# One product per token on half the rows of the array: the scatter product of an expert layer, without the zero blocks in its moving operand

## The chip, the cores and the metric

The kernel runs on one core of a Trainium2 chip. The metric is device time in microseconds (us): the median of the runs of one kernel, all of them on one core. Engines are named as the profile names them: PE is TensorE's matmul, PEld its weight load, DVE VectorE, ACT ScalarE, POOL GpSimd, SP SyncE, which issues the DMAs.

## The reference, cut to what matters

```python
x = L0_attn_x                                   # 2 x 2048 x 256
xn = _layernorm(x)
x = x + attn(xn) + ffn(xn)

# ffn: 8 heads, each picks 8 of 4096 experts for a token
q = (rmsnorm(xn) @ w_q.T).reshape(b, t, H, 2, DK)
sim1 = einsum('bthd,hkd->bthk', q[..., 0, :], keys[:, :, 0, :])
sim2 = einsum('bthd,hkd->bthk', q[..., 1, :], keys[:, :, 1, :])
...                                             # top 8 of each, top 8 of the 64 sums: fs, fi
wd = expert_down[fi]
wu = expert_up[fi]
hidden = gelu(einsum('btd,bthkd->bthk', xn, wd), approximate=False)
hidden = hidden * relu(fs)
return einsum('bthk,bthkd->btd', hidden, wu)
```

A token thus picks 64 experts out of 4096, each with a weight. Attention is over windows of 128 tokens with 16 heads of 64 and 16 extra keys.

## The kernel before

The 4096 tokens are 16 blocks (NI) of 256 tokens (two windows of 128). The kernel has two stages, each a block of engine programs with a loop over the 16 blocks.

**Stage 1** does layernorm, attention and the choice of the experts. It writes the attention output, the normalised tokens and a small table to memory; the table holds, for every token, its 64 picks as a row number, a column number and a weight. Inside it, `qk` computes scores. It starts with two mask products on all 128 rows (line 928) and then issues its head products, which contract over 64 dimensions: heads with even and odd number lie on rows 0 to 63 and 64 to 127 and write to different PSUM banks (line 934).

**Stage 2** gathers nothing. For a block it multiplies all 4096 experts with all 256 tokens, `dps` (`split3`, lines 256 to 258), applies Gelu on ACT into one of two sets of slots in `early` (line 1159), multiplies with a dense matrix c of weights that is zero but for the 64 picks of each token (DVE, `times_c`, line 1251), and multiplies with the second expert matrix into `ups` (`up`, line 1322).

The matrix c is made on PE by one-hot products. An expert is a pair (row of 128, column of 32). For one token, `left` is 1 where a pick has this row number (picks x 128) and `right` is the weight where a pick has this column number (picks x 32); their product over the 64 picks is the token's 128 x 32 block of c. The weight is kept as two f16 parts (s = 0, 1), which are summed in PSUM. As a token has only 64 picks, two tokens share the 128 rows: rows 0 to 63 are the picks of token q of the first half of the window, rows 64 to 127 those of token q of the second half. So that their sums don't mix, `right` has 64 columns with zeros outside two blocks: columns 0 to 31 hold the weights of the upper rows alone, columns 32 to 63 those of the lower rows. The zeros come from `hmask` through `wpart` (line 1198).

A piece (`c_piece`, line 1309) is 8 such pairs of tokens, 2 products each: 16 products, every one with its own load of 128x128 bf16 weights (`left`) and 64 moving columns of f16. A block has 16 pieces (NP). The piece n writes the PSUM bank `cps[n % 3]`; before it PE waits for `mul_done` of the piece that used that bank three pieces ago, and for `u_ready` at every fourth piece, as one build of `left` and `right` serves four. The vector engine builds them in four steps (`left` line 1214, `onehot` line 1222, `right` in two halves, line 1231) placed between its calls of `times_c`: the builds 0 and 1 of a block stand ahead of its first `times_c`, the others after numbers 3 to 6 and 7 to 10.

The order on PE is written out by hand. In a block, after the 16 groups of `dps`, each of the pieces 0 to 7 is followed by four chunks of `up` for the previous block's second window; then comes piece 8, then eight times four chunks of `up` for this block's first window with the pieces 9 to 15 between. Each chunk is an f32 product of 128x128 weights and 256 columns, recorded as two instructions of PE. The very first block has no previous one, so its pieces 0 to 8 follow each other without `up`.

PSUM in stage 2: two `dps` banks, three `cps` banks, two `ups` banks, each of 2 KB per partition, one left free. At the start of stage 2 the `cps` and `ups` banks also serve in turn (`turn`) for 16 transposes of the first expert matrix. SP loads the table of the next block after `p_w`, which the last instruction of `prepare` (lines 1189 to 1198) signals.

Of the kernel before, what the change touches and what calls it, by code (L numbers as in the profile page):

```python
# [32 lines left out]
P = 128  # L33
# [7 lines left out]
def attention_experts(nc, x, gamma, w_qkv, w_out, pm_k, pm_v, w_q, keys, expert_down, expert_up, norm_w, out):  # L41
# [23 lines left out]
    with ExitStack() as whole:  # L65
# [969 lines left out]
        with ExitStack() as ctx:  # L1035
# [18 lines left out]
            hmask = sb("hmask", [P, 2], F32)  # L1054
            left = [sb(f"left{n}", [P, UQ, P], BF16) for n in range(2)]
            onehot = sb("onehot", [P, UQ, LO], F16)
            right = [sb(f"right{n}", [P, UQ, 2, 2, LO], F16) for n in range(2)]
# [3 lines left out]
            wpart = sb("wpart", [P, W, NC, 2, 2, 2], F16)  # L1061
# [5 lines left out]
            cps = [ps(f"cps{n}", [P, PC, 2, LO]) for n in range(3)]  # L1067
# [23 lines left out]
            turn = [c[:].rearrange("p q e c -> p (q e c)") for c in cps] + [b[:] for b in ups]  # L1091
# [43 lines left out]
            @block.gpsimd  # L1135
            def _(pool):
                pool.iota(iota[:], pattern=[[1, P]], base=0, channel_multiplier=0,
                          allow_small_or_imprecise_dtypes=True).then_inc(c_iotab, 1)
                pool.memset(hmask[:], 1.0).then_inc(c_iotab, 1)
                pool.wait_ge(c_iotab, 2)  # L1140

                pool.affine_select(out=hmask[:, 0:1], in_=hmask[:, 0:1], compare_op=ALU.is_ge, fill=0.0, base=63,
                                   pattern=[[0, 1]], channel_multiplier=-1).then_inc(c_iotab, 1)
                pool.affine_select(out=hmask[:, 1:2], in_=hmask[:, 1:2], compare_op=ALU.is_ge, fill=0.0, base=-64,
                                   pattern=[[0, 1]], channel_multiplier=1).then_inc(c_iotab, 1)
# [24 lines left out]
            def _(dve):  # L1170
# [9 lines left out]
                dve.wait_ge(c_iotab, 4)  # L1180

                def prepare(i, first):
# [13 lines left out]
                    for half in range(2):  # L1196
                        for s in range(2):
                            last = dve.tensor_scalar(out=wpart[:, :, :, s, half],  # L1198
                                                     in0=part[:, s].unsqueeze(3).broadcast_to([P, W, NC, 2]),
                                                     scalar1=hmask[:, half:half + 1], scalar2=None, op0=ALU.mult)  # L1200
                    last.then_inc(p_w, 1)

                def build(i, u, first):
# [23 lines left out]
                    def right_rows(s):  # L1227
                        dve.wait_ge(u_one, NUN * i + u + 1)
                        qs = slice(q0 + s * UQ // 2, q0 + (s + 1) * UQ // 2)
                        hs = slice(s * UQ // 2, (s + 1) * UQ // 2)  # L1230
                        ins = dve.tensor_tensor(  # L1231
                            out=right[u % 2][:, hs].rearrange("p q s e (c d) -> p q (s e) c d", d=2),
                            in0=onehot[:, hs].rearrange("p q (c d) -> p q c d", d=2).unsqueeze(2).broadcast_to(
                                [P, UQ // 2, 4, LO // 2, 2]),
                            in1=wpart[:, w, qs].rearrange("p q s e d -> p q (s e) d").unsqueeze(3).broadcast_to(
                                [P, UQ // 2, 4, LO // 2, 2]), op=ALU.mult)
                        if s == 1:
                            ins.then_inc(u_ready, 1)
# [3 lines left out]
                def times_c(i, par, n):  # L1242
# [6 lines left out]
                    for half in range(2):  # L1249
                        gv = tok[:, :, half, q0:q0 + PC]  # L1250
                        last = dve.tensor_tensor(out=gv, in0=cps[n % 3][:, :, half].rearrange("p q c -> p c q"),  # L1251
# [36 lines left out]
            def _(pe):  # L1288
# [11 lines left out]
                def c_piece(i, n, first):  # L1300
# [3 lines left out]
                    if n >= 3 or not first:  # L1304
                        pe.wait_ge(mul_done, NP * i + n - 2)
                    u, pc = n // 4, n % 4
                    for q in range(PC):
                        for s in range(2):
                            last = pe.matmul(cps[n % 3][:, q], left[u % 2][:, pc * PC + q],  # L1309
                                             right[u % 2][:, pc * PC + q, s], start=(s == 0), stop=(s == 1))  # L1310
# [68 lines left out]
```

## Time and profile before

| | |
|---|---|
| median of 3 runs (lowest, highest) | 1937.69 us (1937.23, 1938.15) |
| the profiled execution | 1939.46 us |
| its span, first to last instruction | 1937.7 us |
| mean granted TensorE clock | 0.989 of full speed |
| stage 1, stage 2 (span) | 0 to about 952 us, 954 to 1937.7 us |
| instructions on PE, all of them with a weight load | 15932 |

The page gives, for each engine, the busy time and its share of the span; for each group of instructions the line, the engine, the tiles, the shapes, the count, busy time, mean duration, and the idle time of the engine ahead of it with what ended it. The timeline lists instructions in order of their start; neighbours of the same line are merged, with their count behind an x, and the second number is then the time from the first start to the last end. An instruction of PE overlaps the next: its duration includes its way through the array, so the rate is read from starts and not from durations.

### The profile page before, as it was taken

The page shows a single profiled execution, that of the slowest core. Times are in us where ns is not written, and L with a number is a line of the kernel's source. Part 1 is how long each engine was busy: PE and PEld are TensorE (multiplying, and loading weights), DVE is VectorE, ACT ScalarE, POOL GpSimd, SP SyncE. Part 2 cuts the span into 40 slices and gives each one's busy share as a digit, 9 for nine tenths or more (in the row PEclk, how much of TensorE's full clock was granted, in tenths as well). Part 3 has the DMA queues.
Part 4 walks back from the last instruction along what each step waited for, and adds up shares of the span by engine and source line. Part 5 has one row for each costly group of instructions (what it writes and reads, how often), then busy time and mean ns, then how long its engine had stood idle before and what let it go on. Part 6 is the DMA issues. An engine that isn't in the chain of part 4 may idle for free.

```text
span 1937.7 us, 43165 instructions
## 1 busy us (share of the span) xinstructions
PE 1855.9 (96%) x15932; PEld 1655.1 (85%) x15932; DVE 1369.2 (71%) x4660; ACT 620.2 (32%) x1750; POOL 79.2 (4%) x207
## 2 busy tenths in 40 slices
PE   4999999999999999999489999999999999999999
PEld 4888888888888888888389998998989989899898
DVE  4388888888988888889866556564565655656554
ACT  2554454555544544555211111011111111111110
POOL 1000000000000000000000000000000000000000
PEclk9999999999999999999699999999999999999999
DMA  5000000000000000002200000000000000000000
GB/s 169 19 22 29 31 31 29 31 23 26 18 29 31 31 29 31 31 24 99 117 17 10 24 27 28 26 22 8 27 28 27 22 7 27 28 25 24 8 27 12
DMA packets 42720, 61.64 MB, mean 32 GB/s; under 512 B 5232, under 2 KB 38000, under 8 KB 42096
## 3 DMA queue, kind: packets, MB, share of 16 engines
q1 hardware_dynamic: 42608, 59.92, 9.3%
q8 instruction: 98, 1.61, 0.3%
q14 instruction: 14, 0.11, 0.0%
HBM read 39.78 MB, written 20.12 MB: 31 GB/s over the span
## 4 chain that ended last, share of the span: by engine, by line
PE 49%; issue 1%; DVE 1%; ACT 0%; DVEq 0%
PE ups L1322 24%; PE dps L256 6%; PE dps L258 6%; PE dps L257 6%; PE cps L1309 6%; PE cps L1297 0%; DVE early L1251 0%; PE ups L1297 0%; DVE right L1231 0%; DVE left L1214 0%; ACT early L1159 0%; DVE onehot L1222 0%; DVE res L1260 0%; DVEq L1259 0%
## 5 line engine op out<-in xcount | busy, mean ns | idle before, releaser
L1322 PE MATMUL ups<-upw,early 128*128 128x256 f32 x2048 | 504.9, 390 | 0.0
L1251 DVE TENSOR_TENSOR early<-cps,early 128x256 f32<-128x256 f32 x512 | 192.8, 419 | 364.4 <-PE cps L1309 191.6
L1322 PEld LDWEIGHTS ups<-upw,early 128*128 128x128 f32 x2048 | 371.1, 191 | 40.4
L1159 ACT ACTIVATE early<-dps 128x512 f32<-128x512 f32 x256 | 153.2, 598 | 766.5 <-PE dps L258 766.5
L256 PE MATMUL dps<-zb,wd_l 128*128 128x256 f32 x1024 | 289.5, 283 | 15.6 <-issue 15.6
L257 PE MATMUL dps<-zb,wd_h 128*128 128x256 f32 x1024 | 286.3, 280 | 0.0
L258 PE MATMUL dps<-zb,wd_h 128*128 128x256 f32 x1024 | 286.2, 280 | 0.0
L454 ACT ACTIVATE prob<-sim,negmax 128x144 f32<-128x144 f32 x512 | 188.5, 387 | 68.7 <-DVE negmax L690 68.7
L256 PEld LDWEIGHTS dps<-zb,wd_l 128*128 128x128 f32 x1024 | 193.1, 189 | 19.5 <-issue 19.3
L257 PEld LDWEIGHTS dps<-zb,wd_h 128*128 128x128 f32 x1024 | 193.1, 189 | 0.2
L258 PEld LDWEIGHTS dps<-zb,wd_h 128*128 128x128 f32 x1024 | 193.1, 189 | 0.0
L1309 PEld LDWEIGHTS cps<-right,left 128*128 128x128 bf16 x4096 | 152.9, 98 | 40.9 <-DVE right L1231 3.7
L1309 PE MATMUL cps<-right,left 128*128 128x64 f16 x4096 | 161.5, 193 | 6.0 <-DVE right L1231 3.6
L1231 DVE TENSOR_TENSOR right<-onehot,wpart 128x2048 f16<-128x2048 f16 x128 | 153.3, 1218 | 1.1
L256 PE MATMUL aux<-zhl,wqkv_l 128*128 128x256 f32 x512 | 148.1, 289 | 1.7 <-DVE zhl L545 1.0
L1214 DVE TENSOR_TENSOR left<-ids,iota 128x4096 bf16<-128x4096 bf16 x64 | 146.2, 2285 | 3.0 <-DVE wpart L1198 2.8
L258 PE MATMUL aux<-zhl,wqkv_h 128*128 128x256 f32 x512 | 145.7, 285 | 0.0
L257 PE MATMUL aux<-zhl,wqkv_h 128*128 128x256 f32 x512 | 145.3, 284 | 0.0
L965 PE MATMUL pvb<-v,probT 128*128 128x64 f32 x1024 | 127.7, 268 | 0.0
L965 PEld LDWEIGHTS pvb<-v,probT 128*128 128x128 f32 x1024 | 124.2, 192 | 0.0
L690 DVE TENSOR_REDUCE negmax<-sim 128x4 f32<-128x576 f32 x128 | 94.7, 749 | 26.4 <-PE sim L934 24.6
L454 ACT ACTIVATION_READ_ACCUMULATOR prob<-sim,negmax 128x1 f32 x512 | 108.4, 212 | 0.0
(162 smaller groups left out, 3090.7 us busy)
## 6 DMA issues: line engine op xcount, KB each, us to landing
z_scratch<-zhl SPq DMA_DIRECT2D x16, 512.0 KB, 2.6
zb<-z_scratch SPq DMA_DIRECT2D x16, 512.0 KB, 3.6
xin<-in_L_attn_x SPq DMA_DIRECT2D x17, 256.0 KB, 2.6
xres<-in_L_attn_x SPq DMA_DIRECT2D x16, 256.0 KB, 2.6
out<-y SPq DMA_DIRECT2D x32, 128.0 KB, 1.7
early<-in_L_ffn_expert_down SPq DMA_DIRECT2D x1, 4096.0 KB, 12.6
upw<-in_L_ffn_expert_up SPq DMA_DIRECT2D x1, 4096.0 KB, 14.6
yb<-out SPq DMA_DIRECT2D x32, 128.0 KB, 2.1
```

Source lines behind the costliest of these rows:

```text
L256: pe.matmul(outp, wl, xh, start=first, stop=False)
L257: pe.matmul(outp, wh, xl, start=False, stop=False)
L258: return pe.matmul(outp, wh, xh, start=False, stop=last)
L454: last = act.activation(prob[n // 2 % 2][:, slot, :], sim[n % 2][:, par, j * KJ:(j + 1) * KJ], ACT.Exp, bias=negmax[:, n, par, j:j + 1], s ...
L690: dve.tensor_reduce(out=negmax[:, n], in_=sim[n % 2][:, :, 0:2 * KJ].rearrange("p e (j k) -> p e j k", k=KJ), axis=AX.X, op=ALU.max, negat ...
L965: pe.matmul(pvb[:, slot * DH:(slot + 1) * DH], probT[n % 2][:, hh], v[:, n // 4, head * DH:(head + 1) * DH], start=(slot == 0), stop=False)
L1159: act.activation(slots(par)[:, :, 2 * m:2 * m + 2].rearrange("p w c t -> p c w t"), dps[m % 2][:].rearrange("p c (w t) -> p c w t", w=W), ...
L1214: dve.tensor_tensor(out=left[u % 2][:].rearrange("p q (c d) -> p q c d", d=2), in0=ids[:, 0, w, q0:q0 + UQ].unsqueeze(2).broadcast_to([P, ...
L1231: ins = dve.tensor_tensor(out=right[u % 2][:, hs].rearrange("p q s e (c d) -> p q (s e) c d", d=2), in0=onehot[:, hs].rearrange("p q (c d) ...
L1251: last = dve.tensor_tensor(out=gv, in0=cps[n % 3][:, :, half].rearrange("p q c -> p c q"), in1=gv, op=ALU.mult)
L1309: last = pe.matmul(cps[n % 3][:, q], left[u % 2][:, pc * PC + q], right[u % 2][:, pc * PC + q, s], start=(s == 0), stop=(s == 1))
L1322: last = pe.matmul(ups[w][:, 0:D], slots(par)[:, w, c], upw[:, c], start=(c == 0), stop=(c == LO - 1))
```

## The change

The masked 64 columns go. A piece issues, for each pair and each s, two products of 64 rows and 32 columns: one on rows 0 to 63 for the first token, one on rows 64 to 127 for the second. So a piece has 32 products and 32 weight loads, on half the rows each. The two tokens of a pair write into different PSUM banks: `cps` becomes two buffers of two banks each, of which the first half of each bank is used (`c_slot`), and PE waits before piece n for `mul_done` of piece n - 2 instead of n - 3. `right` and `wpart` lose the axis of the zero blocks (half their size), `hmask` and its three POOL instructions go, and `prepare` makes `wpart` with 2 copies instead of 4 multiplications. `turn` has six banks instead of five. `left`, `onehot`, `times_c` (but for where it reads), `up` and `dps` are as they were.

```diff
-            right = [sb(f"right{n}", [P, UQ, 2, 2, LO], F16) for n in range(2)]
+            right = [sb(f"right{n}", [P, UQ, 2, LO], F16) for n in range(2)]
...
-            wpart = sb("wpart", [P, W, NC, 2, 2, 2], F16)
+            wpart = sb("wpart", [P, W, NC, 2, 2], F16)
...
-            cps = [ps(f"cps{n}", [P, PC, 2, LO]) for n in range(3)]
+            cps = [ps(f"cps{n}", [P, 2, 2 * PC, LO]) for n in range(2)]
...
-            turn = [c[:].rearrange("p q e c -> p (q e c)") for c in cps] + [b[:] for b in ups]
+            turn = [c[:, e].rearrange("p q c -> p (q c)") for c in cps for e in range(2)] + [b[:] for b in ups]
+
+            def c_slot(n):
+
+                return cps[n % 2][:, :, 0:PC]
...
-                pool.memset(hmask[:], 1.0).then_inc(c_iotab, 1)
-                pool.wait_ge(c_iotab, 2)
...
-                dve.wait_ge(c_iotab, 4)
+                dve.wait_ge(c_iotab, 1)
...
-                    for half in range(2):
-                        for s in range(2):
-                            last = dve.tensor_scalar(out=wpart[:, :, :, s, half],
-                                                     in0=part[:, s].unsqueeze(3).broadcast_to([P, W, NC, 2]),
-                                                     scalar1=hmask[:, half:half + 1], scalar2=None, op0=ALU.mult)
+                    for s in range(2):
+                        last = dve.tensor_copy(wpart[:, :, :, s],
+                                               part[:, s].unsqueeze(3).broadcast_to([P, W, NC, 2]))
...
-                            out=right[u % 2][:, hs].rearrange("p q s e (c d) -> p q (s e) c d", d=2),
+                            out=right[u % 2][:, hs].rearrange("p q s (c d) -> p q s c d", d=2),
                             in0=onehot[:, hs].rearrange("p q (c d) -> p q c d", d=2).unsqueeze(2).broadcast_to(
-                                [P, UQ // 2, 4, LO // 2, 2]),
-                            in1=wpart[:, w, qs].rearrange("p q s e d -> p q (s e) d").unsqueeze(3).broadcast_to(
-                                [P, UQ // 2, 4, LO // 2, 2]), op=ALU.mult)
+                                [P, UQ // 2, 2, LO // 2, 2]),
+                            in1=wpart[:, w, qs].unsqueeze(3).broadcast_to([P, UQ // 2, 2, LO // 2, 2]), op=ALU.mult)
...
-                        last = dve.tensor_tensor(out=gv, in0=cps[n % 3][:, :, half].rearrange("p q c -> p c q"),
+                        last = dve.tensor_tensor(out=gv, in0=c_slot(n)[:, half].rearrange("p q c -> p c q"),
                                                  in1=gv, op=ALU.mult)
...
-                    if n >= 3 or not first:
-                        pe.wait_ge(mul_done, NP * i + n - 2)
+                    if n >= 2 or not first:
+                        pe.wait_ge(mul_done, NP * i + n - 1)
                     u, pc = n // 4, n % 4
                     for q in range(PC):
                         for s in range(2):
-                            last = pe.matmul(cps[n % 3][:, q], left[u % 2][:, pc * PC + q],
-                                             right[u % 2][:, pc * PC + q, s], start=(s == 0), stop=(s == 1))
+                            for e in range(2):
+                                rows = slice(e * DH, (e + 1) * DH)
+                                last = pe.matmul(c_slot(n)[:, e, q], left[u % 2][rows, pc * PC + q],
+                                                 right[u % 2][rows, pc * PC + q, s], start=(s == 0), stop=(s == 1))
                     last.then_inc(c_done, 1)
```

## Rows read from the trace of the kernel before

**Rows 1.** The page, busy time (us, share of the span) and instructions by engine.
```profile
PE 1855.9 (96%) x15932; PEld 1655.1 (85%) x15932; DVE 1369.2 (71%) x4660; ACT 620.2 (32%) x1750; POOL 79.2 (4%) x207
```
**Rows 2.** The page, groups of instructions: busy us, mean ns, then idle before.
```profile
L1322 PEld LDWEIGHTS ups<-upw,early 128*128 128x128 f32 x2048 | 371.1, 191 | 40.4
...
L1309 PE MATMUL cps<-right,left 128*128 128x64 f16 x4096 | 161.5, 193 | 6.0 <-DVE right L1231 3.6
L1231 DVE TENSOR_TENSOR right<-onehot,wpart 128x2048 f16<-128x2048 f16 x128 | 153.3, 1218 | 1.1
```
**Rows 3.** Timeline (start us, duration us, engine, line), one step of stage 2 and its neighbours.
```profile
1402.66 0.63 PE L1309 MATMUL cps<-right,left 128*128 128x64 f16 x16
1403.10 1.60 PEld L1322 LDWEIGHTS ups<-upw,early 128*128 128x128 f32 x8
1403.13 1.97 PE L1322 MATMUL ups<-upw,early 128*128 128x256 f32 x8
1403.33 0.76 DVE L1251 TENSOR_TENSOR early<-cps,early 128x256 f32<-128x256 f32 x2 [1.28 <-PE cps L1309]
...
1434.96 1.60 PEld L1322 LDWEIGHTS ups<-upw,early 128*128 128x128 f32 x8
```
**Rows 4.** Timeline, the first two products and weight loads of that `up`.
```profile
1403.10 0.30 PEld L1322 LDWEIGHTS ups<-upw,early 128*128 128x128 f32 x2
...
1403.13 0.68 PE L1322 MATMUL ups<-upw,early 128*128 128x256 f32 x2
```
**Rows 5.** Timeline of stage 1: masks on 128 rows, heads on 64, next product on 128.
```profile
499.22 0.40 PE L256 MATMUL aux<-wqkv_h,zhl 128*128 128x512 f32 x1
...
499.93 0.42 PE L928 MATMUL sim<-maskneg,identb 128*128 128x288 bf16 x2
500.27 0.76 PE L934 MATMUL sim<-kT,qT 64*128 64x144 f32 x8
500.97 0.42 PE L928 MATMUL sim<-maskneg,identb 128*128 128x288 bf16 x2
501.32 0.76 PE L934 MATMUL sim<-kT,qT 64*128 64x144 f32 x8
502.01 0.50 PE L256 MATMUL aux<-wqkv_h,zhl 128*128 128x512 f32 x1
```
**Rows 6.** Timelines cut short: one mask product, then two, four, six head products have started.
```profile
499.93 0.30 PE L928 MATMUL sim<-maskneg,identb 128*128 128x288 bf16 x1
...
500.27 0.19 PEld L934 LDWEIGHTS sim<-kT,qT 64*128 64x128 f32 x2 [0.24 <-issue]
500.27 0.39 PE L934 MATMUL sim<-kT,qT 64*128 64x144 f32 x2
...
500.27 0.52 PE L934 MATMUL sim<-kT,qT 64*128 64x144 f32 x4
...
500.27 0.64 PE L934 MATMUL sim<-kT,qT 64*128 64x144 f32 x6
```
**Rows 7.** One line's products: duration ns min/median/max, first and last start us.
```profile
L934 PE MATMUL sim<-kT,qT x1024: 282/283/388, 62.4 to 910.0; 64*128 64x144 f32 x171
```
**Rows 8.** Products of 64 columns on all rows, f32: timeline, then their group.
```profile
507.20 1.00 PE L965 MATMUL pvb<-v,probT 128*128 128x64 f32 x8
...
L965 PE MATMUL pvb<-v,probT 128*128 128x64 f32 x1024 | 127.7, 268 | 0.0
```
**Rows 9.** Timeline of stage 2, DVE with the build of `left` in it.
```profile
1407.88 0.75 DVE L1251 TENSOR_TENSOR early<-cps,early 128x256 f32<-128x256 f32 x2 [1.52 <-PE cps L1309]
1408.55 2.28 DVE L1214 TENSOR_TENSOR left<-ids,iota 128x4096 bf16<-128x4096 bf16 x1
1410.75 0.75 DVE L1251 TENSOR_TENSOR early<-cps,early 128x256 f32<-128x256 f32 x2
1411.42 0.68 DVE L1222 TENSOR_TENSOR onehot<-ids,iota 128x1024 f16<-128x1024 bf16 x1
```
**Rows 10.** Timeline of the first block of stage 2, its pieces without `up` between.
```profile
993.52 0.52 PEld L1309 LDWEIGHTS cps<-right,left 128*128 128x128 bf16 x16 [2.34 <-DVE early L1251]
993.52 0.64 PE L1309 MATMUL cps<-right,left 128*128 128x64 f16 x16 [2.23 <-DVE early L1251]
993.99 0.74 DVE L1251 TENSOR_TENSOR early<-cps,early 128x256 f32<-128x256 f32 x2
994.65 1.21 DVE L1231 TENSOR_TENSOR right<-onehot,wpart 128x2048 f16<-128x2048 f16 x1
...
997.72 1.04 PE L1309 MATMUL cps<-right,left 128*128 128x64 f16 x16 [3.55 <-DVE right L1231]
...
998.57 3.75 PE L1322 MATMUL ups<-upw,early 128*128 128x256 f32 x8
```
**Rows 11.** Busy time by stretch: length, PE, PEld, DVE, ACT, POOL, then PE clock.
```profile
500.00:560.00 60.00, 59.73 (x446) 51.08 (x446) 53.24 (x259) 31.33 (x107) 4.58 (x11) 1.00 0.07 25
...
997.70:999.70 2.00, 1.98 (x19) 1.81 (x20) 2.00 (x3) 0.00 (x0) 0.00 (x0) 0.50 0.03 8
```

More of the change, by code:

```diff
@@ L1053, in attention_experts @@
             iota = sb("iota", [P, P], BF16)
-            hmask = sb("hmask", [P, 2], F32)
             left = [sb(f"left{n}", [P, UQ, P], BF16) for n in range(2)]
             onehot = sb("onehot", [P, UQ, LO], F16)
-            right = [sb(f"right{n}", [P, UQ, 2, 2, LO], F16) for n in range(2)]
+            right = [sb(f"right{n}", [P, UQ, 2, LO], F16) for n in range(2)]
             tb = sb("tb", [P, W, 3, NC], F32)
@@ L1138, in _ @@
                           allow_small_or_imprecise_dtypes=True).then_inc(c_iotab, 1)
-                pool.memset(hmask[:], 1.0).then_inc(c_iotab, 1)
-                pool.wait_ge(c_iotab, 2)
[L1142 to L1145, printed above, removed]
             @block.scalar
```

## The prediction

> **What bounds the kernel now.** I read the busy times first: PE works for 96% of the span, DVE for 71%, the others for far less [rows 1]. The change touches stage 2 alone, so the next view is the timeline there. Its unit is a step of one piece of 16 scatter products and eight `up` instructions. The same load of `up` weights starts at 1403.10 and, 14 steps on, at 1434.96 [rows 3], so a step takes 31.86 / 14 = 2.276 us. PE has no gap in it, while DVE waits 1.28 us of it for PE. PE's rate of work in this stretch is the bound, and what the change is worth is what it does to the PE side of a step.
>
> The step splits as follows. The 16 scatter products last 0.63 us in all and one lasts 0.193 [rows 2, 3], so they start every (0.63 - 0.193) / 15 = 0.029 us, and a piece takes 16 x 0.029 = 0.47. The first two `up` products reach 0.68 us, all eight 1.97 [rows 3, 4], so the later ones start every (1.97 - 0.68) / 6 = 0.215; eight are 1.72. What is left, 2.276 - 0.47 - 1.72 = 0.08, is the first f32 weight load after the scatter products: the second load ends 0.30 after the first began, against 0.19 for one [rows 2, 4], so such a load takes 0.11, and most of it shows.
>
> **Part 1, the products themselves.** A piece now has 32 products and 32 loads instead of 16 and 16, each on half the rows with half the columns. What a pair (one product on each half) costs decides. The only 64-row products in the trace are the head products of stage 1. Two weight loads and two products have started by 500.3, four products by 500.5 to 500.6, six by 500.7 [rows 6]; the eight reach 0.39, 0.52, 0.64 and 0.76 us as pairs are added [rows 5, 6]. So pairs start together, every 0.12 us, and that is also the distance of the two mask products, 0.42 - 0.30 [rows 5, 6], which have 288 columns to stream, as has a head product of 144 f32 columns in two passes. Two halves thus work in the time of one, weight loads included: two serial f32 loads of 0.11 would not fit. On the full array eight f32 products of 64 columns take 1.00 us, one every (1.00 - 0.268) / 7 = 0.105 [rows 8], which is the load.
>
> For f16 with 32 columns no row exists, so I bound it. Upper end: no overlap, and a half product is no cheaper than a whole one now: 32 x 0.029 = 0.94 per piece, +0.47. Lower end: the halves overlap and only their columns count: 32 columns fewer than 64 at full clock (the head products' 288 columns in 0.12) save 0.013, so a pair takes 0.016 and a piece 0.26, -0.21. Middle: the halves overlap as they do in stage 1, but a 128-column bf16 weight load takes about the 0.029 that it is seen to take now, as each half must still be loaded 16 times; then a piece stays at 0.47 and the change is 0. I take the middle. For it: in f32 with few columns the load sets the rate [rows 8]; and no row has bf16 loads closer together than 0.029. Queueing of the doubled instruction count doesn't speak against it in the rows: within 0.01 us two loads and two products start [rows 6], and during the 1.72 us of `up` the sequencer has time to run ahead.
>
> The Trainium skill (TensorE: Matmul & The Clock Gate, Part 1) says that the start-to-start distance of matmuls never drops below about 25 ns, however few columns. By that a piece would take 32 x 0.025 = 0.80 us, +0.33. The head products, in pairs with less than 10 ns between their starts, don't show such a floor between the two halves, so I give it to the rival below and not to the sum.
>
> **Part 2, changing between whole and half array.** Each piece now stands between products on 128 rows. Stage 1 has this change too. The second mask product starts at 499.93 + 0.12 = 500.05 and has streamed at 500.17 or 500.18; the first head load and product start at 500.27, 0.09 late, where otherwise loads are fetched under the running product. The way back is alike: the last pair starts at 500.27 + 0.76 - 0.28 = 500.75 [rows 5, 7] and has streamed at 500.87; the next mask product starts at 500.97, 0.10 late, and the second time the next product at 502.01, after 501.92, 0.09 late [rows 5]. After each change the first weight load is bare as well: the head products of the first pair last 0.39 against a median of 0.28 [rows 6, 7], and the f32 product at 502.01 lasts 0.50 against 0.40 for its kind [rows 5].
>
> In a step of stage 2 the way in costs 0.09 plus a bare bf16 load of 0.03, 0.12 in all. The way out costs 0.095 plus a bare f32 load of 0.107, of which 0.08 is paid today: 0.12. Together 0.24 us per round trip. Round trips: blocks 1 to 15 have 16 pieces, each alone between other products, 240; block 0 has pieces 0 to 8 in one, then seven: 8. So 248 x 0.24 = +59.5 us. Bounds: nothing if a change were free here (no row excludes it for f16), 0.30 per trip (+74) if all loads are bare and nothing is paid today. Rows put it near 0.24.
>
> **Part 3, DVE.** `right` goes from 2048 to 1024 elements per partition: 1.22 becomes about 0.68, the duration of `onehot` with 1024 [rows 2, 9]. That is 0.54 x 128 = 69 us of DVE's time, and the copies for `wpart` save a little more. It is worth nothing in the steady steps, as DVE waits there for PE (1.28 to 1.52 per step without a build) [rows 3, 9]. It is worth something only in block 0, where pieces 0 to 8 follow without `up` and PE waits for DVE: 3.55 us before piece 8, for `right` [rows 10]. Two halves of `right` lie in that wait: -1.1 us. Piece 8 and the first `up` run there at a granted clock of 0.50, which is the 1.2 GHz level, after PE sat idle in the waits before [rows 10, 11], 1.04 instead of 0.63 and 3.75 instead of 1.97, a loss of 2.2 that might vanish with shorter idle time. So -1.1, between 0 and -3.3.
>
> **Part 4, two buffers instead of three.** PE waits for `times_c` of piece n - 2. Queued behind this wait are the piece, and then `up`. The worst place is the build of `left` after a `times_c`: that one ends 0.75 us after it starts, `left` takes 2.28, the next `times_c` 0.75 more [rows 9], so it ends about 3.8 after the end of its predecessor's piece m; it is piece m + 3 that needs it, and that starts 3 x 2.276 - 0.47 = 6.4 after. Slack 2.5 us: cost 0. Without that cover (block 0) DVE sets the pace anyway: `times_c` takes 0.74 [rows 10], a piece 0.47; if a piece took 0.94, eight pieces would lose 0.2 each, 1.6 us. `times_c` reads as many elements from PSUM as before: 0. POOL's three instructions and the sixth bank in `turn` lie in the first microseconds of stage 2, beside work that DVE and ACT pace: 0. SP's load of the table comes half a microsecond earlier after `prepare`, and nothing waits for it.
>
> The sum: 0 + 59.5 - 1.1 = +58.4 us. The terms are differences within one profiled execution of 1939.46 us (span 1937.7, 1.8 around it); the median of the runs is 1937.69, and I add them to that: 1996. The clock stays: where stage 1 makes the same changes of array, it is granted 1.00, the 2.4 GHz level [rows 11].
>
> **The rivals.**
> - *Serial halves.* The overlap fails for short products, since load and product of each half pass one gate one after the other (issue, or a bf16 load that needs the whole array's path). For it: four instructions per 0.029 us would be twice the rate that this trace shows for long. Against it: the pairs of stage 1. Price up to 0.47 x 256 pieces = +120 on top: 1996 + 120 = 2116. By the 25 ns of the Trainium skill's page above it would be 2081.
> - *Columns alone count.* The middle term becomes -0.21 x 256 = -54: 1942, about what the changes of array cost. Against it: the load's 0.029.
> - *Faster.* The same, and the changes of array hide in stage 2 (a bf16 load of half the rows might start under the running f32 product). It decides at the point where a round trip costs less than the 0.21 saved in a piece; with trips free, 1937.7 - 54 - 1 = 1883. For it: the trips of the trace are all between f32 and masks of 288 columns. Against it: every trip that I read costs 0.09 each way.
> - *Slow weight load.* The bf16 load now takes 0.029 where the f32 one takes 0.107; if the quick way needs all 128 rows, a pair costs 0.107, a piece 1.71, +1.24 x 256 = +317: 2313. Against it: the row shows that quick load only at 128 rows, so nothing excludes it.
>
> The Trainium skill's rule (TensorE: Matmul & The Clock Gate, Weight-path perf modes) ties the quick load to 128 columns and a type other than f32, which both hold after the change; by it this last case would not occur, and no row here shows it for 64 rows.
>
> **How the numbers follow.** The forecast, 1996 (1990 to 2012 for its own terms): 0.42. Serial halves, 2040 to 2117 with partial overlap counted: 0.28. Columns alone, 1938 to 1946: 0.12. Slow load: 0.10. Faster: 0.08. The range must reach from columns alone to serial halves to hold 0.82: 1940 to 2120. This kernel's measurement can tell 0.2%, 3.9 us, from no change. Faster 0.08; same, from the columns-alone case, 0.05; slower 0.87.
>
> **What would show it.** In the timeline of a step after the change: the piece's first to last start (0.47 if the middle holds, 0.26 or 0.93 otherwise), the gap from the last `up` start to the first scatter product (0.31 instead of 0.215), the start of the first `up` 0.09 later than the last pair has streamed; `right` at 0.68; a step of 2.52 us; DVE idle longer; no wait of PE on line 1251's product outside block 0. The prediction is wrong if the halves don't start in pairs, if the weight load lasts as an f32 one, or if the steps show no gap at the change of rows.

## The result, and the profile after

The changed kernel takes 1988.6 us (median of 4 runs, 1985.93 to 1989.99) against 1937.92 for the kernel before in the same comparison. The ratio is 1.026, with a 95% interval of 1.0242 to 1.0278: slower by 50.7 us, where 58.4 were forecast. The profiled execution took 1989.99 us, its span 1988.2.

The page of the changed kernel, busy time by engine, and the two groups of the scatter product, answer to [rows 1, 2]:

```profile
PE 1903.7 (96%) x20028; PEld 1652.0 (83%) x20028; DVE 1291.5 (65%) x4628; ACT 620.2 (31%) x1750; POOL 78.9 (4%) x204
...
L1304 PEld LDWEIGHTS cps<-right,left 64*128 64x128 bf16 x8192 | 119.3, 93 | 85.0 <-issue 77.5
L1304 PE MATMUL cps<-right,left 64*128 64x32 f16 x8192 | 144.6, 174 | 5.1 <-DVE early L1244 3.8
```

Twice as many scatter products are busy for less time than before (144.6 against 161.5 us), yet 77.5 us of idle time have appeared ahead of their weight loads, with no engine named as the one that ended them. DVE is 77.7 us less busy, and nothing is gained by it. The timeline of the changed kernel, one step and the beginning of the next, answers to [rows 3]:

```profile
1427.12 0.56 PE L1304 MATMUL cps<-right,left 64*128 64x32 f16 x32
1427.61 1.59 PEld L1317 LDWEIGHTS ups<-upw,early 128*128 128x128 f32 x8
1427.61 1.99 PE L1317 MATMUL ups<-upw,early 128*128 128x256 f32 x8
...
1429.53 0.47 PEld L1304 LDWEIGHTS cps<-right,left 64*128 64x128 bf16 x32 [0.33 <-issue]
...
1430.03 1.99 PE L1317 MATMUL ups<-upw,early 128*128 128x256 f32 x8
```

A step takes 1430.03 - 1427.61 = 2.42 us, 0.144 more than before. The 32 products start within 0.56 - 0.17 = 0.39 us, one every 0.0125, a pair every 0.025; the piece is 0.40 instead of 0.47. `up` is 1.72 as before. The edges are the rest, 2.42 - 0.40 - 1.72 = 0.30 instead of 0.08.

The steps explain 248 x 0.144 = 36 us of the 50.7. To find the rest I measured whole blocks, by the first instruction of `prepare` in successive blocks. Timelines of DVE, first the kernel before, then the changed one:

```profile
1378.77 0.49 DVE L1189 CAST ids<-tb 128x256 bf16<-128x256 f32 x2
1437.79 0.49 DVE L1189 CAST ids<-tb 128x256 bf16<-128x256 f32 x2
1499.27 0.49 DVE L1189 CAST ids<-tb 128x256 bf16<-128x256 f32 x2
```
```profile
1397.54 0.48 DVE L1185 CAST ids<-tb 128x256 bf16<-128x256 f32 x2
1459.49 0.50 DVE L1185 CAST ids<-tb 128x256 bf16<-128x256 f32 x2
1525.58 0.49 DVE L1185 CAST ids<-tb 128x256 bf16<-128x256 f32 x2
```

The first distance is a plain block, 59.02 before and 61.95 after. In the second the loop jumps back (it holds two blocks, so six times): 61.48 and 66.09. The plain block is longer by 2.93 us, 2.30 of it by its 16 steps. The other 0.6 lies in `dps`, whose products start a little further apart. Timelines of PE, 24 products in each, before and after:

```profile
1138.31 0.28 PE L257 MATMUL dps<-zb,wd_h 128*128 128x256 f32 x1
...
1141.11 0.28 PE L257 MATMUL dps<-zb,wd_h 128*128 128x256 f32 x1
```
```profile
1142.93 0.28 PE L257 MATMUL dps<-zb,wd_h 128*128 128x256 f32 x1
...
1145.82 0.28 PE L257 MATMUL dps<-zb,wd_h 128*128 128x256 f32 x1
```

That is 2.80 / 24 = 0.117 against 2.89 / 24 = 0.120 us. And each pass of the loop stops PE ahead of `dps` for longer. Timelines of PE, before and after, the same pass:

```profile
1438.39 0.38 PE L256 MATMUL dps<-zb,wd_l 128*128 128x256 f32 x1 [1.43 <-issue]
```
```profile
1461.65 0.38 PE L256 MATMUL dps<-zb,wd_l 128*128 128x256 f32 x1 [2.99 <-issue]
```

In some passes a second stop of about 1 us follows. The six blocks with a pass take 18.1 us more than six plain ones before the change and 25.9 after it. Of these 7.8 us, 4.6 are the stops themselves. Waits of PE in stage 2, before and after (us in total, times, longest):

```profile
PE dps L256 <- issue: 15.6, 12, 2.0
```
```profile
PE dps L256 <- issue: 20.2, 8, 3.1
```

Most of the other 3.2 is the clock. Behind four of the six passes the granted clock of the changed kernel was at the 1.2 GHz level for some 3 us, in the kernel before behind one. Busy time by stretch in the changed kernel, behind a pass without and one with the fall (the granted clock is the third number from the end, the count in the first brackets that of products):

```profile
1465.00:1468.00 3.00, 3.00 (x27) 3.00 (x27) 3.00 (x3) 1.07 (x2) 0.00 (x0) 1.00 0.02 5
...
1590.00:1593.00 3.00, 3.00 (x17) 3.00 (x17) 2.96 (x4) 0.60 (x1) 0.00 (x0) 0.54 0.02 5
```

A block with a pass is longer than a plain one by its stops and 0.1 to 0.4 us where the clock stays, and by 1.1 to 1.8 us more than its stops where it falls. The length of the stop alone doesn't tell which: a stop of 2.99 us was followed by no fall, one of 2.0 us in the kernel before by one.

The account of the span, +50.5: 15 blocks of 16 steps, +34.6; `dps` in them, +9.2; passes, +7.8; all up to the second block's `prepare`, -1.3. The last holds eight more steps and `dps`, +1.7, so about 3 us were saved there; 1.0 of that lies ahead of the first block's `prepare` (966.28 us instead of 967.28) and doesn't come from this change's products. The four terms leave 0.2 us. The timeline of block 0, piece 8, answers to [rows 10]:

```profile
995.71 0.61 PE L1304 MATMUL cps<-right,left 64*128 64x32 f16 x32 [1.25 <-DVE right L1225]
...
996.37 3.63 PE L1317 MATMUL ups<-upw,early 128*128 128x256 f32 x8
```

PE's wait for `right` is 1.25 instead of 3.55 us, but it waits in smaller parts before. Piece 8 itself takes 0.61 instead of 1.04, both at the 1.2 GHz level, and the first `up` still runs at half speed.

### The profile page after: what moved, and what is told of

It is laid out like the page before. It is cut to its first block, busy times and chain, and to the rows that moved or that the text cites. A ratio compares the mean times of both kernels' runs of the same rounds, so it can differ in the third digit from the quotient of the medians.

```text
span 1988.2 us, 51321 instructions
## 1 busy us (share of the span) xinstructions
PE 1903.7 (96%) x20028; PEld 1652.0 (83%) x20028; DVE 1291.5 (65%) x4628; ACT 620.2 (31%) x1750; POOL 78.9 (4%) x204
## 4 chain that ended last, share of the span: by engine, by line
PE 50%; issue 1%; DVE 1%; ACT 0%; DVEq 0%
PE ups L1317 25%; PE dps L256 6%; PE dps L258 6%; PE dps L257 6%; PE cps L1304 6%; PE cps L1290 0%; DVE early L1244 0%; PE ups L1290 0%; DVE left L1208 0%; DVE right L1225 0%; ACT early L1155 0%; DVE onehot L1216 0%; DVE res L1253 0%; DVEq L1252 0%
## 5 line engine op out<-in xcount | busy, mean ns | idle before, releaser
L1317 PE MATMUL ups<-upw,early 128*128 128x256 f32 x2048 | 510.0, 393 | 0.1
L256 PE MATMUL dps<-zb,wd_l 128*128 128x256 f32 x1024 | 295.2, 288 | 20.3 <-issue 20.2
L257 PE MATMUL dps<-zb,wd_h 128*128 128x256 f32 x1024 | 292.1, 285 | 0.0
L258 PE MATMUL dps<-zb,wd_h 128*128 128x256 f32 x1024 | 292.0, 285 | 0.0
L256 PEld LDWEIGHTS dps<-zb,wd_l 128*128 128x128 f32 x1024 | 199.0, 194 | 23.6 <-issue 23.4
L257 PEld LDWEIGHTS dps<-zb,wd_h 128*128 128x128 f32 x1024 | 199.2, 195 | 0.2
L258 PEld LDWEIGHTS dps<-zb,wd_h 128*128 128x128 f32 x1024 | 199.0, 194 | 0.0
L1304 PEld LDWEIGHTS cps<-right,left 64*128 64x128 bf16 x8192 | 119.3, 93 | 85.0 <-issue 77.5
L1304 PE MATMUL cps<-right,left 64*128 64x32 f16 x8192 | 144.6, 174 | 5.1 <-DVE early L1244 3.8
L568 DVE FIND_INDEX8 topi<-top,sc 128x8 uint32<-128x64 f32 x512 | 100.6, 217 | 0.0
```

What stands on the lines that cost most here:

```text
L256: pe.matmul(outp, wl, xh, start=first, stop=False)
L257: pe.matmul(outp, wh, xl, start=False, stop=False)
L258: return pe.matmul(outp, wh, xh, start=False, stop=last)
L568: last = dve.max_index(topi[:, m], top[:, m], s3[:, m])
L1304: last = pe.matmul(c_slot(n)[:, e, q], left[u % 2][rows, pc * PC + q], right[u % 2][rows, pc * PC + q, s], start=(s == 0), stop=(s == 1))
L1317: last = pe.matmul(ups[w][:, 0:D], slots(par)[:, w, c], upw[:, c], start=(c == 0), stop=(c == LO - 1))
```

## The experiments

**What sets the pace of a piece.** First, the halves one after the other:

```diff
-                    for q in range(PC):
-                        for s in range(2):
-                            for e in range(2):
+                    for e in range(2):
+                        for q in range(PC):
+                            for s in range(2):
```

> The changed kernel, in each piece first the 16 products of the upper rows and then the 16 of the lower rows, instead of alternating. Now a pair takes 0.0245 us, 0.40 per piece. Theory 'each half has its own pace of 0.0245 per load and product and the halves overlap': a piece takes 32 x 0.0245 = 0.78, a step 2.42 + 0.39 = 2.81, the kernel about 2088. Rival 'one gate for all products at 0.0122 each, the overlap is not what helps': a piece stays at 0.40 and the kernel at 1989.

It took 2070.2 us (one run, as have all kernels below for which no count is given). Timelines of PE in this kernel, a piece cut short after 8, 12 and 20 products, then whole:

```profile
1476.79 0.36 PE L1304 MATMUL cps<-right,left 64*128 64x32 f16 x8
...
1476.79 0.46 PE L1304 MATMUL cps<-right,left 64*128 64x32 f16 x12
...
1476.79 0.58 PE L1304 MATMUL cps<-right,left 64*128 64x32 f16 x20
...
1476.79 0.88 PE L1304 MATMUL cps<-right,left 64*128 64x32 f16 x32
```

Products 8 to 12 start every (0.46 - 0.36) / 4 = 0.025 us, and the plain block is 67.05, 0.32 per step longer. So the overlap of the halves is what makes 32 products as short as they are: on one half a load with its product takes as long as a pair on both. The single gate of 0.0122 for all products is excluded. The size, 0.39 in the expectation, was a fifth too high, as the halves still overlap where they meet: the eight products 13 to 20 start within 0.12 us, one every 0.015, so that the 32 starts spread over 0.88 - 0.17 = 0.71 us and not 0.78.

Second, the same number of products on all rows (the two tokens of a pair mix, so the result is another one):

```diff
-                                rows = slice(e * DH, (e + 1) * DH)
-                                last = pe.matmul(c_slot(n)[:, e, q], left[u % 2][rows, pc * PC + q],
-                                                 right[u % 2][rows, pc * PC + q, s], start=(s == 0), stop=(s == 1))
+                                last = pe.matmul(c_slot(n)[:, e, q], left[u % 2][:, pc * PC + q],
+                                                 right[u % 2][:, pc * PC + q, s], start=(s == 0), stop=(s == 1))
```

> The changed kernel with its 32 products per piece on all 128 rows each, 32 columns (the two tokens of a pair are then mixed in the result). There is no change of rows, and the halves can't overlap. Theory: without the changes of rows the distance from the last `up` start to the first product goes back from 0.31 to 0.21 and the exit is short again; products follow every 0.0245, a piece takes 0.78 and a step 1.72 + 0.78 + 0.08 = 2.58, the kernel about 2030. Rival 'the floor of a product with its load is lower on the whole array, and the pair's 0.0245 is the price of two halves': a piece takes 32 x 0.016 = 0.51, a step 2.31.

It took 2041.7 us. Timeline of PE:

```profile
1449.22 1.97 PE L1316 MATMUL ups<-upw,early 128*128 128x256 f32 x8
1451.03 0.95 PE L1303 MATMUL cps<-right,left 128*128 128x32 f16 x32
1451.84 1.97 PE L1316 MATMUL ups<-upw,early 128*128 128x256 f32 x8
```
```profile
PEld cps L1303 <- issue: 0.5, 2, 0.3
```

One product every (0.95 - 0.18) / 31 = 0.025, the same as a pair of halves; a step of 2.62, 0.04 more than expected, which over 256 pieces is most of the 12 us between 2030 and the time. The second fence is from the waits of PE's weight loads in stage 2: the idle time ahead of the scatter loads, 77.5 us in the changed kernel, is 0.5 here. With 128 rows on both sides there is no gap, at the same number of columns and of instructions.

Third and fourth, the number of columns. One kernel streams 64 columns in each half product (the result is not the one wanted), one streams 16 in those of the second part (columns 16 to 31 get the first part alone):

```diff
-                                last = pe.matmul(c_slot(n)[:, e, q], left[u % 2][rows, pc * PC + q],
-                                                 right[u % 2][rows, pc * PC + q, s], start=(s == 0), stop=(s == 1))
+                                last = pe.matmul(cps[n % 2][:, e, 2 * q:2 * q + 2], left[u % 2][rows, pc * PC + q],
+                                                 right[u % 2][rows, pc * PC + q, 0:2], start=(s == 0), stop=(s == 1))
```

> The changed kernel with 64 moving columns in each half product instead of 32 (both parts of the weights at once, twice, so that the result is not the one wanted; 64 columns of each bank per pair). Theory 'a half's pace is the larger of a floor of about 0.0245 for load and product and its columns': 64 columns at 2.4 GHz and the small gap are 0.029 on the full array, so a pair goes from 0.0245 to 0.029, a piece from 0.40 to 0.47, a step by 0.07, the kernel to about 2007. Rival 'the pair is bound by the issue of four instructions': 0.0245 stays and the kernel at 1989. Rival 'columns of the two halves add': 0.05 per pair, +0.42 per step.

```diff
+                                cols = slice(0, LO // (1 + s))
-                                last = pe.matmul(c_slot(n)[:, e, q], left[u % 2][rows, pc * PC + q],
-                                                 right[u % 2][rows, pc * PC + q, s], start=(s == 0), stop=(s == 1))
+                                last = pe.matmul(c_slot(n)[:, e, q, cols], left[u % 2][rows, pc * PC + q],
+                                                 right[u % 2][rows, pc * PC + q, s, cols], start=(s == 0), stop=(s == 1))
```

> The changed kernel with 16 columns instead of 32 in the products of the second part (s = 1; columns 16 to 31 get the first part alone, the rest of the result is as before). Theory 'floor': the pair stays at 0.0245, the kernel at 1989. Rival 'columns, plus a gap': pairs of s = 1 take 0.0067 less, 8 per piece 0.05, the kernel 14 us less, 1975.

With 64 columns 2010.1 us and a plain block of 63.15, +0.075 per step: a pair takes 0.029, as long as one product of 64 columns took on the whole array before. With 16 columns the plain block is 61.84, 0.007 less per step where columns would have given 0.05; the single time, 1984.1, lies 4.5 below the median, and 3.4 of that are in the passes of the loop (22.5 instead of 25.9). So at 32 columns and fewer it is a floor for a load with its product that counts, 0.025 us for each half. Which of the two instructions makes the floor stays open.

**What an edge costs.** First, the changed kernel with half the products (the second part of the weights is left out):

```diff
-                        for s in range(2):
+                        for s in range(1):
...
-                                                 right[u % 2][rows, pc * PC + q, s], start=(s == 0), stop=(s == 1))
+                                                 right[u % 2][rows, pc * PC + q, s], start=(s == 0), stop=True)
```

> The changed kernel without the products of the second f16 part of the weights (s = 1 is left out, so the result has only the first part), 16 products per piece instead of 32. Theory 'a piece is 0.0245 per pair plus a fixed cost for each change of rows': a step falls by 8 x 0.0245 = 0.20 to 2.22, the gaps at the change of rows stay (0.31 from the last `up` start to the first product, 0.10 from the last product to the first `up`), and the kernel takes 1988.6 - 256 x 0.20 = 1937, and some 7 us less where the stop of PE at the loop's head (2.99 us ahead of `dps`, against 1.43 before the change) comes from a queue filled by the doubled number of instructions: it falls to about 1.5. Rival 'the gap depends on how many half products stand between': the gaps shrink too. Rival for the loop's head 'more instructions to fetch': it falls only in part, by the share of the instructions that go.

It took 1932.0 us. Waits of PE's weight loads in stage 2, the changed kernel, then this one:

```profile
PEld cps L1304 <- issue: 77.5, 233, 0.5
```
```profile
PEld cps L1304 <- issue: 77.7, 233, 0.7
```

The plain block falls from 61.95 to 58.75, 0.200 per step, exactly the 8 pairs of 0.025. The idle time at the edges stays to 0.2 us, so it is a price per edge, not per product. The passes of the loop cost 17.0 us instead of 25.9.

Second, four pieces in a row between stretches of 16 chunks of `up`, in the changed kernel and in the kernel before. The two kernels have their bank and wait rules adapted; the order on PE is the same:

```diff
-                    for n in range(8):
-                        c_piece(i, n, first)
-                        if not first:
-                            up(i - 1, 1 - par, 1, 4 * n, 4, isinstance(i, int) and i == 1)
...
+                    for u in range(NUN):
+                        for n in range(4 * u, 4 * u + 4):
+                            c_piece(i, n, first)
+                        if u >= 2:
+                            up(i, par, 0, 16 * (u - 2), 16, first)
+                        elif not first:
+                            up(i - 1, 1 - par, 1, 16 * u, 16, isinstance(i, int) and i == 1)
...
-                return cps[n % 2][:, :, 0:PC]
+                return cps[n % 4 // 2][:, :, n % 2 * PC:(n % 2 + 1) * PC]
...
-                    dve.wait_ge(c_done, NP * i + n + 1)
+                    dve.wait_ge(c_done, NP * i + n // 2 * 2 + 2)
...
-                    if n >= 2 or not first:
-                        pe.wait_ge(mul_done, NP * i + n - 1)
+                    if n % 4 == 0 and (n > 0 or not first):
+                        pe.wait_ge(mul_done, NP * i + n)
```

> The changed kernel with four pieces in a row between two stretches of `up` of 16 chunks: 4 changes of rows each way per block instead of 16. The four banks of `cps` are filled, DVE waits for both pieces of a bank, PE for all products of the previous four. Theory 'each change of rows has a fixed price': today a piece and its edges take 0.70 (0.40 of products, 0.30 at the edges), a block 16 x 0.70; with four edges 16 x 0.40 + 4 x 0.30 = 7.6, 3.6 less per block, 54 us for 15 blocks. Theory 'the stop at the loop's head is hidden as far as the queue runs ahead of PE': 16 chunks of `up` (7 us of work in 64 instructions) now stand at the block's end, so the stop of about 3 us falls below 0.5, in 7 passes some 15 to 25 us. Block 0 waits a little more for DVE, +2. Together 1910 to 1922. Rival 'what costs is the interleaving of bf16 and f32 products, not the change of rows': the same for the edges, but then the kernel before, grouped likewise, gains as much. Rival for the loop: the stop stays near 3 us, and the time is 1935 to 1940.

> The kernel before the change with the same grouping: four pieces of 16 products on 128 rows in a row, one of four banks for each, then 16 chunks of `up`. There is no change of rows to save, only the bare f32 load of 0.08 at 12 of 16 exits: 1.0 per block, 15 us. The stop at the loop's head goes as in the other kernel (about 1.4 and 0.9 us, in 7 passes up to 16 us). Together 1905 to 1915; block 59.02 to 58.0. The rival of the run above (interleaving costs as such) expects 3 or more per block here too.

The first took 1915.4 us (4 runs each), ratio 0.9881 to the kernel before (0.9864 to 0.9897), the second 1911.3, ratio 0.9859 (0.9843 to 0.9876). Timelines of PE, the grouped kernel of the change, then the one of before:

```profile
1391.92 7.17 PE L1317 MATMUL ups<-upw,early 128*128 128x256 f32 x32
1399.02 1.76 PE L1304 MATMUL cps<-right,left 64*128 64x32 f16 x128
1400.72 7.17 PE L1317 MATMUL ups<-upw,early 128*128 128x256 f32 x32
```
```profile
1391.04 7.15 PE L1322 MATMUL ups<-upw,early 128*128 128x256 f32 x32
1398.03 2.03 PE L1309 MATMUL cps<-right,left 128*128 128x64 f16 x64
1399.90 7.15 PE L1322 MATMUL ups<-upw,early 128*128 128x256 f32 x32
```

Four pieces with `up` take 8.80 and 8.86 us, the scatter products 1.60 and 1.87 of it by their starts. The plain blocks fall from 61.95 to 58.41 and from 59.02 to 58.03; most of the rest of the gain lies in the passes of the loop. Twelve edges fewer are worth 3.54 / 12 = 0.295 us each with a change of rows and 0.99 / 12 = 0.083 each without, as the steps had been taken apart: 0.30 and 0.08. Mixing bf16 and f32 products as such costs only the 0.08, which excludes the rival of that expectation.

**The stop at the loop's head.** Waits of PE in stage 2, the changed kernel grouped by four, then the kernel before grouped by four:

```profile
PE dps L256 <- issue: 5.9, 6, 1.2
```
```profile
PE dps L256 <- issue: 5.1, 6, 1.2
```

The passes cost 25.9 us over plain blocks in the changed kernel and 6.2 and 5.5 in the grouped ones, where no fall of the clock follows them. The grouped kernel has as many PE instructions as the changed one, so their number alone doesn't make the stop. Nor do half products as such: the kernel with 32 products on all rows stops for 21.6 us, the changed one for 20.2. The kernels order by how long PE works on the last 64 products and loads of the loop (64 is what 16 chunks of `up` have), taken from their starts in the traces:

| kernel | last 64 instructions, us | stops ahead of `dps`, us |
|---|---|---|
| grouped by four, change and before | 6.8, 6.8 | 5.9, 5.1 |
| before; change with half the products | 3.9, 3.8 | 15.6, 14.8 |
| change; change on all rows | 2.0, 2.2 | 20.2, 21.6 |
| halves apart; 64 columns; 16 columns | 2.2, 2.1, 2.0 | 19.7, 19.3, 19.2 |

The three kernels with unused bytes, below, have the loop's end of the changed one and stop for 16.8 to 19.9 us, which shows the spread. The order fits a next pass which is fetched beside the queued work, but the fetch and the depth of a queue are argued from this and not measured. Nor is it the whole of it: in the kernel with 16 columns the first stop was 1.49 and 1.59 us in two passes and 2.8 to 3.2 in four, by the same program.

**The slower `dps`.** The change had taken away `hmask`, and with it 32 bytes ahead of everything after `iota`; `right` and `wpart` shrank as well. So the moving operand `zb` stands elsewhere: at byte 195904 of its partition instead of 205152. The seven kernels with `zb` at that byte (the changed one and the six made from it above) all start a `dps` product every 0.120 us, however their scatter products stand. Three kernels put unused bytes into the changed one:

```diff
+            pad = sb("pad", [P, 8], F32)
             left = [sb(f"left{n}", [P, UQ, P], BF16) for n in range(2)]
```

> The changed kernel with an unused tensor of 32 bytes put ahead of `left`. It moves `left`, `right`, the tables and `zb`, the moving operand of `dps`, by 32 bytes, to the place within 64 bytes that they had before the change (the removed `hmask` took that room). In the changed kernel the `dps` products start every 0.1195 us instead of 0.1163, 0.6 us per block. Theory 'place of the operand': 0.1163 again, 16 blocks x 192 x 0.0032 = 9.8 us less, about 1979. Rival 'something else slows them' (the doubled instruction stream, the changed PSUM banks): 0.1195 stays and the time stays at 1988.6.

```diff
+            pad = sb("pad", [P, 8], F32)
             zb = sb("zb", [P, 2, KD, BLK], F32R)
```

> The changed kernel with the 32 unused bytes directly ahead of `zb`, so that of all operands of PE only `zb` moves. Theory 'the place of `zb` within 64 bytes sets the pace of `dps`': 0.1163 between products, the plain block 61.33 as with the bytes ahead of `left`. Rival 'the place of `left` or `right` did it, through VectorE's traffic or the scatter products': 61.95 stays.

```diff
+            pad = sb("pad", [P, 16], F32)
             zb = sb("zb", [P, 2, KD, BLK], F32R)
```

> The same with 64 bytes ahead of `zb`. Theory 'the place within 64 bytes': `zb` stands again at a multiple of 64, 0.1195 between products, plain block 61.95. Rival 'any move of `zb` against the two weight tensors helps': 61.33.

With the bytes ahead of `left` it took 1983.0 us (4 runs), ratio to the kernel before 1.0227 (1.0209 to 1.0244); with 32 bytes ahead of `zb` 1981.8, with 64 bytes 1982.3. Timelines of DVE, plain block of the first, the second and the third:

```profile
1391.67 0.49 DVE L1186 CAST ids<-tb 128x256 bf16<-128x256 f32 x2
1453.00 0.49 DVE L1186 CAST ids<-tb 128x256 bf16<-128x256 f32 x2
```
```profile
1394.46 0.48 DVE L1186 CAST ids<-tb 128x256 bf16<-128x256 f32 x2
1455.79 0.49 DVE L1186 CAST ids<-tb 128x256 bf16<-128x256 f32 x2
```
```profile
1393.02 0.49 DVE L1186 CAST ids<-tb 128x256 bf16<-128x256 f32 x2
1454.55 0.49 DVE L1186 CAST ids<-tb 128x256 bf16<-128x256 f32 x2
```

61.33, 61.33 and 61.53, against 61.95. Moving `zb` with the two buffers behind it, which PE doesn't read, by 32 bytes does all of it, 0.62 us a block; `left` and `right` have no part in it. But 64 bytes give 0.42 of the 0.62, so my rule (the place within 64 bytes) is refuted; what the rule is stays open. Nor is 61.33 quite steady: of the plain blocks inside the loop two of five in the first kernel and one in the second took 61.54, as all do in the third. The times fell by 5.6, 6.8 and 6.3 us, where 9.8 had been expected of the first. There the passes of the loop cost 29.2 us instead of 25.9; two of them were followed by a low clock for twice as long as any in the changed kernel.

**Both together.** The grouped kernel of the change with the 32 bytes ahead of `left`:

> The changed kernel grouped by four pieces, with the 32 bytes ahead of `left` on top. If the two effects are independent, the block of the grouped kernel falls by the 0.62 us that the 32 bytes took from the ungrouped one, 58.41 to 57.8, below the 58.03 of the kernel before grouped likewise; 16 blocks x 0.62 = 10 us: 1915.4 - 10 = 1905.5, against 1911.3 for that one. Rival: the operand's place matters only beside something that the grouping took away; then 1915.

1907.2 us (5 runs), ratio to the kernel before 0.983 (0.9817 to 0.9844). The plain block is 57.78 to 58.00. It is the fastest of all, 1.7% below the kernel before. Against the kernel before grouped likewise (0.9859, 0.9843 to 0.9876) the intervals just touch, so that half rows are the better form once they are grouped is likely and not settled.

## Why the prediction held, and where it didn't

The sign, the bound and the largest term were right: PE's rate is the bound in the steady steps, and each change between 128 and 64 rows costs, as stage 1 showed. But 50.7 against 58.4 is nearer than the terms deserve, and that is luck: two of them missed on one side, by 25 us together, and two causes were not seen on the other, 18 us (58.4 - 18 - 7 + 9.9 + 7.8 = 51). Even so 1988.6 lies just under the 1990 to 2012 that I gave my own terms; only the wide range, which had to hold the rivals too, takes it in.

- *Part 1, the pace of a pair.* The halves overlap, as the head products had shown; running them apart costs 0.32 per step. The term of 0 was mis-sized: I took the pair at 0.029, the pace of a product before, on the ground that no row showed loads closer together. It is 0.025, and a piece is 0.40, not 0.47: -0.07 x 256 = -18 us. The 0.029 had been the 64 columns: halves with 64 columns take 0.029 again, and whole rows with 32 take 0.025. The Trainium skill (TensorE: Matmul & The Clock Gate, Part 1) says about 25 ns between starts however few columns; the trace agrees with that number on one half (0.025) and on the whole array (0.025), and differs where two halves alternate, for which I had kept it out of the sum: there 0.025 holds a pair. It was the best number for the floor of a half, and I had used it only for the serial rival.
- *Part 2, the edges.* Forecast 0.24 on top of today's 0.08, measured 0.295 - 0.083 = 0.21 by the grouped kernels: -7 us over 248 round trips. The gap stands in the steps as read in stage 1 (the last `up` product starts at 1427.61 + 1.99 - 0.39 = 1429.21, has streamed 0.215 later, and the next load starts at 1429.53, 0.10 late). By the starts in the trace the way in costs 0.11, a product 0.096 late and a first pair that takes 0.014 more than the others, where I had put 0.03 for its bare load; the way out costs 0.10, an `up` product 0.080 late and the next one 0.021 later still. I had 0.12 for each. That the changes would be hidden, the rival for a faster kernel, is excluded: 77.5 us of idle time for the loads, and gaps at both edges of every step.
- *Part 3, DVE.* `right` takes 0.685 us on average, as read off `onehot`, and 77.7 us of DVE time are gone without use. Block 0 gave back about 2 us instead of the 1.1 forecast, 0.4 of it in piece 8 itself; the clock there stayed at half, so the 2.2 us that it might have given back besides did not come.
- *Part 4, two buffers.* No wait of PE for line 1244 in the steady steps, as worked out; in block 0 they are 3.8 us in four waits instead of 2.2 in one [rows 10], against a shorter wait for `right`.
- *Not seen.* The change moves `zb`, +0.62 us in each of 16 blocks, 9.9. And the six passes of the loop cost 7.8 more, 4.6 in the stops and most of the rest in a lower clock behind them, where I had written that the clock stays. I took the `issue` stops ahead of `dps` as given and never asked what covers them: they are short where much work stands at the loop's end, and the change had altered what stands there. My sum had no line for either.

The rivals: serial halves (2116), columns alone (1942), a slow weight load (2313) and faster (1883) all fell by their own marks in the timeline: a pair in 0.025 (serial halves needed 0.058 and columns alone 0.016), a bf16 load of 93 ns, gaps at both edges.

## What to carry to other kernels

Halving the rows of short products doesn't halve anything when a product is already near the floor of a load with its product: here 16 x 0.029 became 16 x 0.025, and 0.21 us were paid for each change of rows and back. When half-array products must stand beside full ones, put them in long runs; here four pieces in a row took 3.5 us off each block, and even the kernel without half products gained 1.4%, about half of it in the passes of its loop. After any edit, compare the pace of untouched loops too: an operand that has moved and a loop's end with other instructions in it cost together as much as a third of this change.

## What the runs showed of the hardware that I had not expected

- The place of a moving operand in memory changes the pace of f32r products of 256 columns: 0.120 us from start to start at byte 195904, 0.117 at 195936 and 205152, 0.118 at 195968.
- A pair of 64-row products with their loads starts every 0.025 us, four instructions in the time in which the whole array takes two.
- PE's stop where a loop jumps back is 3 us or 1 us according to what stands last in the loop; behind stops of 2 to 3 us the granted clock was 0.51 to 0.54 on average over a stretch of 3 us in some passes and 1.00 in others.
- A change between products on 64 and on 128 rows costs about 0.1 us each way, whether 16 or 32 half products stand between; going from the upper to the lower half costs nothing: where they met, eight products started within 0.12 us.
